# Attention layers: neighbouring tiles' segment sums in different PSUM banks, and the carry wait moved to the carry product

### Which function is being tuned?

```python
q = (rowE @ qT).reshape(-1, HEAD, hd)
k = (colE @ kT).reshape(-1, HEAD, hd)
v = (colE @ vT).reshape(-1, HEAD, hd)
att = jnp.clip(jnp.einsum('ehd,ehd->eh', q, k), -10.0, 10.0)
expAtt = jnp.exp(att)
attNorm = jax.ops.segment_sum(expAtt, rows, num_segments=n)[rows]
att = expAtt / (attNorm + 1e-08)
res = (att[..., None] * v).reshape(-1, d)
agg = jax.ops.segment_sum(res, rows, num_segments=n)
out = agg + embeds          # then a layer norm
```

### Which lines change?

The sums of the four tiles lay in one tensor of four blocks of 1 KB for each partition, tiles 0 and 1 in the first 2 KB and tiles 2 and 3 in the second. They are now laid out with the even tiles in the first 2 KB and the odd ones in the second. The wait for the carry copy stands between the two products of a tile instead of ahead of the first. On VectorE the division by the denominator becomes two instructions of two tiles each in place of one of four, and the reader of the denominators takes the new order.

```diff
-        ps_a = ps("ps_a", [P, ET, 2 * D])
+        ps_a = ps("ps_a", [P, 2, ET // 2, 2 * D])
...
-                    dve.tensor_scalar(den[:, 0, :, :], ps_a[:, :, D:VW], EPS_ATT, None, ALU.add).then_inc(den_ready, 1)
+                    dve.tensor_scalar(den[:, 0, :, :].rearrange("p (i b) h -> p i b h", b=2),
+                                      ps_a[:, :, :, D:VW].rearrange("p b i h -> p i b h"), EPS_ATT, None, ALU.add).then_inc(den_ready, 1)
...
-                    dve.tensor_tensor(
-                        avg[:, :, :].rearrange("p j (h d) -> p j h d", h=HEADS),
-                        ps_a[:, :, 0:D].rearrange("p j (h d) -> p j h d", h=HEADS),
-                        den[:, 1, :, :].unsqueeze(3).to_broadcast([P, ET, HEADS, HD]), ALU.mult).then_inc(avg_ready, 1)
+                    for i in range(ET // 2):
+                        o = dve.tensor_tensor(
+                            avg[:, 2 * i:2 * i + 2, :].rearrange("p j (h d) -> p j h d", h=HEADS),
+                            ps_a[:, :, i, 0:D].rearrange("p j (h d) -> p j h d", h=HEADS),
+                            den[:, 1, 2 * i:2 * i + 2, :].unsqueeze(3).to_broadcast([P, 2, HEADS, HD]), ALU.mult)
+                    o.then_inc(avg_ready, 1)
...
-                        nc.scalar.copy(carry[QUAD:, j, :], ps_a[QUAD:, j, 0:VW]).then_inc(carry_ready, 1)
+                        nc.scalar.copy(carry[QUAD:, j, :], ps_a[QUAD:, j % 2, j // 2, 0:VW]).then_inc(carry_ready, 1)
...
-                        need(pe, carry_ready, g * ET + j)
-                        o = pe.matmul(ps_a[:, j, 0:VW], S[:, p2, j, :], vals[:, p2, j, :], start=True, stop=first)
+                        o = pe.matmul(ps_a[:, j % 2, j // 2, 0:VW], S[:, p2, j, :], vals[:, p2, j, :], start=True, stop=first)
                         if not first:
-                            o = pe.matmul(ps_a[:, j, 0:VW], cm[QUAD:, p2, j, :], carry[QUAD:, (j - 1) % ET, :],
+                            need(pe, carry_ready, g * ET + j)
+                            o = pe.matmul(ps_a[:, j % 2, j // 2, 0:VW], cm[QUAD:, p2, j, :], carry[QUAD:, (j - 1) % ET, :],
                                           start=False, stop=True)
```

### Where does the old version spend its time?

The page is one execution under the profiler, slowest core; times in us unless marked ns, Lnnn a source line. Parts: engine busy times, 40 slices in busy tenths (PEclk is TensorE's granted clock), DMA queues, the critical chain, the costliest instruction groups (busy, mean ns, idle before and its releaser), DMA issues. The chain is left out here.

```text
span 4502.5 us, 77439 instructions
## 1 busy us (share of the span) xinstructions
PE 3663.6 (81%) x17865; PEld 2887.4 (64%) x17865; DVE 3242.6 (72%) x12026; ACT 2533.8 (56%) x7221; POOL 2715.5 (60%) x3451
## 2 busy tenths in 40 slices
PE   7777488788878777777756888988799978999997
PEld 2666377677777655555535666766677765776665
DVE  7999698888888755555545777778588884666564
ACT  0444388778778622222223555555599984655553
POOL 0566487677677577777756777676200007777775
PEclk9999799999999976666657999899899997999998
DMA  1222688778878544444434343333266654333342
GB/s 32 71 75 75 131 283 260 244 245 260 262 240 258 185 130 126 127 128 127 127 99 110 107 117 111 102 110 100 96 221 222 222 196 112 103 109 114 113 117 74
DMA packets 504838, 668.65 MB, mean 149 GB/s; under 512 B 120294, under 2 KB 378912, under 8 KB 504552
## 3 DMA queue, kind: packets, MB, share of 16 engines
q1 hardware_dynamic: 410472, 436.66, 31.3%
q0 software_dynamic: 94080, 229.20, 17.7%
HBM read 330.69 MB, written 356.05 MB: 153 GB/s over the span
## 5 line engine op out<-in xcount | busy, mean ns | idle before, releaser
L1997 POOL DMA_INDIRECT g_src_rows<-x_rows,g_gather_idx x196 | 190.7, 973 | 565.7 <-DMA g_gather_idx<-lists 500.5
L1365 POOL DMA_INDIRECT dst_rows<-embed,gather_idx x392 | 389.6, 994 | 155.1 <-issue 118.9
L1365 POOL DMA_INDIRECT src_rows<-embed,gather_idx x392 | 378.4, 965 | 119.5 <-issue 116.4
L1568 ACT COPY carry<-ps_a 32x136 f32<-32x136 f32 x392 | 104.0, 265 | 606.4 <-PE ps_a L1667 597.9
L1079 PE MATMUL ps_hth<-r,rw 128*128 128x256 f32 x1564 | 357.4, 382 | 1.0 <-ACT rw L1012 0.9
L1879 PE MATMUL n_ps_z<-n_wsum,n_hT 128*128 128x256 f32 x1564 | 354.7, 380 | 0.0
L1116 PE MATMUL ps_x<-w2c,e1T 128*128 128x256 f32 (+1 forms) x782 | 210.0, 416 | 161.3 <-DVE x L960 160.8
L1079 PEld LDWEIGHTS ps_hth<-r,rw 128*128 128x128 f32 x1564 | 301.0, 193 | 44.3 <-ACT rw L1012 1.8
L1665 PE MATMUL ps_a<-vals,same_src 128*128 128x136 f32 x784 | 222.0, 372 | 127.7 <-ACT carry L1568 125.8
L1879 PEld LDWEIGHTS n_ps_z<-n_wsum,n_hT 128*128 128x128 f32 x1564 | 290.3, 191 | 35.8
L848 POOL TENSOR_SCALAR n<-e,nmean,rstd 128x128 f32<-128x128 f32 x391 | 170.3, 453 | 208.5 <-DVE rstd L917 208.3
(11 more groups left out here) (251 smaller groups left out, 10909.1 us busy)
## 6 DMA issues: line engine op xcount, KB each, us to landing
embed<-xt SPq DMA_DIRECT2D x194, 528.0 KB
embed<-e SPq DMA_DIRECT2D x194, 264.0 KB, 5.0
x_rows<-x SPq DMA_DIRECT2D x97, 528.0 KB, 5.2
n_x_in<-x_rows SPq DMA_DIRECT2D x97, 528.0 KB
xt<-in_x_dram SPq DMA_DIRECT2D x97, 512.0 KB
out_dram<-n_o_sb SPq DMA_DIRECT2D x97, 512.0 KB, 2.9
keys<-sorted_key_rows SPq DMA_DIRECT2D x98, 256.0 KB, 3.5
krow<-key_rows SPq DMA_DIRECT2D x49, 256.0 KB
```

The lines of the kernel that those rows point to most:

```text
L1365: pool.indirect_dma_start(tile[:, slot, j, :], None, source[:, :], bass.IndirectOffsetOnAxis(idx[:, islot, kind, j:j + 1], 0)).then_inc(lo ...
```

### What were the times without the change?

| what | value |
|---|---|
| median of three runs | 4506.09 us |
| profiled execution | 4504.4 us, span 4502.5 us |
| mean granted TensorE clock | 0.882 |
| TensorE products busy | 3663.6 us (81%) |
| VectorE busy | 3242.6 us (72%) |
| GpSimd busy | 2715.5 us (60%) |
| ScalarE busy | 2533.8 us (56%) |
| carry copies, L1568, both layers | 392 copies, 104.0 us busy, 265 ns each |
| sums by source, L1665 | 784 records, 222.0 us busy, idle ahead of them 127.7 us |

### What was expected?

The prediction took GpSimd's indirect DMAs, 15.6 us a group, to pace the first layer and nearly the second. Some 20 us gained in the second, against at most 5 us for VectorE, made 4506 less about 18, 4488 us, range 4460 to 4513.

### Faster or slower?

The edit saved 1.1% of the run time.

The kernel took 4462.87 us after the change (median of four runs, 4454.76 to 4470.05) beside 4507.18 us before (median of four): 0.9892 of the time, with a 95% interval of 0.9853 to 0.993. That is 44 us less; 18 us less was forecast. Timed once more on another chip the ratio was 0.9911 (0.9883 to 0.9939). The profiled execution took 4470.05 us with a span of 4468.1 us, 34.4 us less than the span before.

A forecast was written before the change was run, and what follows sets the result against it.

The forecast's parts named there:

- the sum that gave 4488 us: Whole kernel: 4506 us before, less about 18 us for the change.
- First layer: GpSimd is the pace: First attention layer: GpSimd issues indirect DMAs without a pause, so no gain apart from one or two us in its last groups.
- Second layer: GpSimd's 43.2 us of waits for finished rows: Second attention layer: these waits are all a faster chain can give back; about half, some 20 us, should go.
- About 0.9 us a group off TensorE: Second layer: about 0.45 us hidden in each of 98 carry waits, 44 us off TensorE over the layer.
- strongest rival: Second layer: VectorE or ScalarE hold finished rows back, nothing is given back, about 4511 us; no chance of its own given.
- The divided VectorE instruction costs at most 5 us: One more VectorE instruction a group: under 0.1 us a group, 5 us at most where VectorE sets the pace.

### Why the forecast of a gain was right, and its size was not

The change gains about 40 us (44 us in one comparison, 36 us in another), nearly all of it in the second attention layer. Moved there alone, the wait brought the kernel from 4499.5 to 4465.4 us; moved in the first layer alone it brought 4498.4 us. The main cause is that in the second layer one sum-by-source product a group, 0.43 us, left the chain that runs from ScalarE's carry copy through TensorE to the next copy, and that the chain of which this is a link, not GpSimd, sets that layer's pace. (From the last carry copy of a group to the next group's first it is 9.6 us as the median, before and after.) The measured 4462.87 us still lies inside the forecast's range of 4460 to 4513 us, but near its end, and the sum that gave 4488 us does not lead there.

**First layer: GpSimd is the pace, and only a microsecond or two are gained. The pace held, the gain was a few us more.** GpSimd issued 77 indirect DMAs in 100 us before and after, and with one issue in twelve left out (the gather of each group's fourth tile of destination rows) the layer fell from 798.5 to 738.4 us. The change does shorten the chain there, and by more than in the second layer. ScalarE's carry copies at the low clock before the change (start, us, and the idle time in front):

```profile
2024.42 0.27 ACT L1568 COPY carry<-ps_a 32x136 f32<-32x136 f32 x1 [1.40 <-PE ps_a L1667]
2026.34 0.27 ACT L1568 COPY carry<-ps_a 32x136 f32<-32x136 f32 x1 [1.66 <-PE ps_a L1667]
```

and after it:

```profile
2020.58 0.27 ACT L1571 COPY carry<-ps_a 32x136 f32<-32x136 f32 x1 [0.66 <-PE ps_a L1670]
2022.08 0.27 ACT L1571 COPY carry<-ps_a 32x136 f32<-32x136 f32 x1 [1.24 <-PE ps_a L1670]
```

The step from copy to copy went from 1.92 to 1.50 us, three times a group. It bought nothing while the groups ran: from 1700 to 2350 us the carry wait fell from 44.5 to 1.2 us and the wait for gathered destination rows rose from 80.4 to 100.2 us. Part of the rest went into slower products, as TensorE's own windows show. Before:

```profile
1600.00:2300.00 700.00, 533.56 (x1840) 0.65 0.45 128
```

and after:

```profile
1600.00:2300.00 700.00, 553.05 (x1826) 0.62 0.45 127
```

It was busy 19.5 us longer for about the same work, at a granted clock of 0.62 in place of 0.65. What gained are the last groups, where GpSimd has no more rows to gather and waits for finished ones. Before and after:

```profile
POOL embed L1380 <- DVE src_rows L1536: 19.0, 3, 7.7
...
POOL embed L1380 <- DVE src_rows L1539: 13.6, 3, 5.1
```

The forecast put that at 1 to 2 us; the layer took 792.5 to 795.4 us in three traces with the wait moved and 798.5 to 803.3 us in three without, 7 us less on the means, of which 4 us are these waits (17.5 to 19.0 us without, 13.6 to 14.2 us with). Where the other 3 us lie is open.

**Second layer: GpSimd's 43.2 us of waits for finished rows are all that a faster chain can give back, and about half of them, 20 us, should go. This is the step that failed.** It took GpSimd for the second layer's pace because it issued 77 in 100 us in the good stretches. It did, and it was still not the pace: spared one issue in twelve, the layer took 851.4 us in place of 836.5. The groups came 16.3 us apart on average, over the 15.6 us that GpSimd needs, and TensorE's waits in the steady part (2440 to 3080 us) hold no wait for gathered rows. These are all of them, before the change:

```profile
PE ps_a L1665 <- ACT carry L1568: 55.6, 77, 3.7
PE ps_kv L1710 <- DVE x_new L1516: 20.5, 39, 0.6
```

What a shorter chain saves therefore counts in full, and not by half of a list of waits. The list was also cut too short: 43.2 us is what a window ending at 3150 us shows, and the whole layer with its drain had 79.9 us. With the wait moved the second layer took 797.4 to 813.4 us in three traces, without it 836.5 to 843.1 us: 34 us less on the means, where 20 us were forecast. The groups then came 15.4 to 15.8 us apart, about what GpSimd needs, and yet with the one gather in twelve left out of the changed kernel too the layer took 809.2 us, no less.

**About 0.9 us a group off TensorE. Half of that.** The forecast counted 98 waits of TensorE and hid a product in each. This error and the last one pull in opposite directions: 0.9 us a group counted in full would have been 44 us. ScalarE's order in one group at the high clock shows that only one of the copies is held up by the products. Before the change:

```profile
2711.01 0.27 ACT L1568 COPY carry<-ps_a 32x136 f32<-32x136 f32 x1
2713.15 0.23 ACT L1581 ACTIVATE vals<-att 128x32 f32<-128x32 f32 x1 [1.88 <-DVE att L1441]
2713.41 0.27 ACT L1568 COPY carry<-ps_a 32x136 f32<-32x136 f32 x1
2714.68 0.27 ACT L1568 COPY carry<-ps_a 32x136 f32<-32x136 f32 x1 [1.01 <-PE ps_a L1667]
```

and after it:

```profile
2743.44 0.27 ACT L1571 COPY carry<-ps_a 32x136 f32<-32x136 f32 x1
2745.58 0.23 ACT L1584 ACTIVATE vals<-att 128x32 f32<-128x32 f32 x1 [1.88 <-DVE att L1441]
2745.83 0.27 ACT L1571 COPY carry<-ps_a 32x136 f32<-32x136 f32 x1
2746.68 0.27 ACT L1571 COPY carry<-ps_a 32x136 f32<-32x136 f32 x1 [0.58 <-PE ps_a L1670]
```

From the first copy to the second it is 2.40 and 2.39 us: the second stands behind the exponential, which waits 1.88 us for VectorE, and no product moves it. From the second to the third it is 1.27 and 0.85 us: here a product left the chain. The third to the fourth took 1.72 us as the median before and after: TensorE's products of `ps_hth` fill that time, and the fourth tile's sum begins behind them without a wait, as in the kernel before:

```profile
2715.54 0.40 PE L1665 MATMUL ps_a<-vals,same_src 128*128 128x136 f32 x2
```

As medians over the layer the second-to-third step went from 1.28 to 0.85 us, so 0.43 us a group left the chain, and the group at the high clock went from 15.04 to 14.52 us; where the remaining 0.1 us lies is open. On the means of three traces without and three with the moved wait it is 0.5 us a group, over 45 groups 23 us of the 34. The forecast's strongest rival had VectorE or ScalarE, in their fixed order, hold the finished rows back, so that nothing is given back. The layer did get shorter, but ScalarE's order is why only one of the two waits a group counted.

**What the other 11 us are.** A fall of TensorE's clock lengthens groups, mostly two of them, and costs less than it did. VectorE's first denominator instruction of two such groups and the next, before the change (granted clock 0.84 and 0.86 in the two):

```profile
2540.56 0.18 DVE L1499 TENSOR_SCALAR den<-ps_a 128x32 f32<-128x32 f32 x1
2557.08 0.19 DVE L1499 TENSOR_SCALAR den<-ps_a 128x32 f32<-128x32 f32 x1 [0.69 <-ACT carry L1568]
2575.65 0.18 DVE L1499 TENSOR_SCALAR den<-ps_a 128x32 f32<-128x32 f32 x1
```

and after it (0.89 and 0.90):

```profile
2735.12 0.18 DVE L1499 TENSOR_SCALAR den<-ps_a 128x32 f32<-128x32 f32 x1
2750.04 0.19 DVE L1499 TENSOR_SCALAR den<-ps_a 128x32 f32<-128x32 f32 x1
2767.78 0.18 DVE L1499 TENSOR_SCALAR den<-ps_a 128x32 f32<-128x32 f32 x1
```

The two groups took 35.1 us, 5.0 over two groups of 15.04, and take 32.7 us, 3.6 over two of 14.52. The falls became cheaper and not rarer: in three traces without the moved wait 62 of 135 groups had a granted clock below 1.00, in three with it 61, and what they took beyond groups at the high clock went from 58.7 to 49.6 us a layer, 9 us less. The layer's beginning, from the first gather to the fourth denominator, went from 71.1 to 68.5 us, and its end, from the last denominator to the last store, from 34.0 to 34.4 us, all on the means of the same traces. Why a fall costs less is not shown.

**The divided VectorE instruction costs at most 5 us. It cost nothing that shows:** the new layout and the divided instruction, with the wait left where it was, ran in 0.9994 of the time (0.9977 to 1.0011).

The Trainium skill, on the page "Perfetto Trace Analysis", section "Matmuls" under "Optimizing Tensor Performance", says that independent groups of matmuls should rotate through different PSUM banks so that the evacuation of one overlaps the next one's matmuls. The traces agree in the second layer once the wait is moved as well, 34 us of 840, and show in the first what the advice is worth where another engine is the pace: 7 us of 801. With the sums in different banks and the wait in its old place nothing was gained.

### What carries over to other kernels?

An engine that issues back to back is not thereby the pace: compare its time a group with the time from group to group, ask whether anybody waits for what it delivers, and, if in doubt, take one of its instructions away and see whether the stage gets shorter. When a wait is to be overlapped, follow the waiting engine's releaser through its own fixed order first: of the three steps from one carry copy to the next in a group of the second layer at the high clock, one was held up by the product that moved. A wait's total can stay the same while the time falls, so judge the change by the step from group to group.

### What did the runs show of the hardware that was not expected?

- Freed of its carry waits in the first layer, TensorE was granted a lower clock on average: from 1600 to 2300 us 0.62 in three traces with the wait moved, 0.64 to 0.65 in three without, and its products took 19.5 us longer in these 700 us (533.56 and 553.05 us). That layer has another pace, so no time was lost there.
- In the second layer the clock still fell for stretches although TensorE was busy for 88% of the time, as the kernel before shows from 2440 to 3080 us: 564.19 us of 640 at a granted clock of 0.92. A fall that lengthened two groups cost 5.0 us in the example before and 3.6 us in the one after; 19 such falls in three traces without the moved wait cost 2.8 to 8.1 us (median 4.8), 19 in three with it 3.2 to 8.6 us (median 3.6).
